# A scaled addition and a quantised MLP's preparation are moved beside the layer norms that precede them

**Trace summary.** One profiled execution on the slowest core, in us unless ns is written; L12 is line 12 of the kernel. 1 busy time (PEld: TensorE's weight loads), 2 busy tenths in 40 slices (PEclk: granted clock), 3 DMA queues, 4 the chain that ended last, 5 costly groups with the idle time before them and its releaser, 6 DMA issues. The chain is left out here.

```text
span 2570.0 us, 32435 instructions
## 1 busy us (share of the span) xinstructions
PE 2131.3 (83%) x10456; PEld 1529.1 (60%) x10456; DVE 1474.4 (57%) x2450; ACT 1049.4 (41%) x2353; POOL 1166.1 (45%) x918
## 2 busy tenths in 40 slices
PE   7897619957999999999877689889996999935996
PEld 5565317735556555565535468745674657725995
DVE  6466404444999999999995645451244236651222
ACT  3213103316888888888863433221121113411221
POOL 1200455541898988989974320031143135423221
PEclk9696759956999999999997579879895979957997
DMA  7003123350111111111110000040122000061112
GB/s 275 11 1 83 45 74 104 103 144 34 39 45 51 50 51 42 43 51 50 51 33 26 1 12 2 16 110 12 35 75 66 1 1 1 1 172 61 37 37 82
DMA packets 74280, 136.71 MB, mean 53 GB/s; under 512 B 13817, under 2 KB 61064, under 8 KB 69189
## 3 DMA queue, kind: packets, MB, share of 16 engines
q1 hardware_dynamic: 60038, 109.12, 14.2%
q0 software_dynamic: 14080, 25.53, 2.9%
HBM read 91.36 MB, written 46.28 MB: 54 GB/s over the span
## 5 line engine op out<-in xcount | busy, mean ns | idle before, releaser
L1969 POOL TENSOR_TENSOR mamba_seen<-mamba_state,mamba_c_all 128x774 f32<-128x774 f32 x256 | 440.9, 1740 | 84.9 <-DVE mamba_state L2266 81.3
L2266 DVE TENSOR_TENSOR_SCAN mamba_state<-mamba_decay,mamba_inject_ps 128x774 f32<-128x774 f32 x256 | 450.0, 1758 | 1.9 <-ACT mamba_decay L2175 1.9
L2049 PE MATMUL mamba_y_ps<-mamba_seen,bimamba_ident 128*128 128x387 f32 x1024 | 376.2, 489 | 1.7 <-POOL mamba_seen L1969 1.5
L2175 ACT ACTIVATE mamba_decay<-mamba_dt,mamba_A 128x256 f32<-128x256 f32 x768 | 329.6, 499 | 10.6 <-DVE mamba_state L2266 9.0
L2252 DVE TENSOR_TENSOR mamba_inject_ps<-mamba_dtu,mamba_b_ps 128x774 f32<-128x774 f32 x256 | 248.1, 969 | 22.7 <-PE mamba_b_ps L2035 13.5
L2049 PEld LDWEIGHTS mamba_y_ps<-mamba_seen,bimamba_ident 128*128 128x128 f32 x1024 | 176.5, 192 | 86.6 <-POOL mamba_seen L1969 4.2
L2964 POOL TENSOR_TENSOR collab_keys<-collab_k_all,collab_mixing 108x1548 f32<-108x1548 f32 (+1 forms) x32 | 89.8, 2827 | 142.6 <-POOLq L67 83.9
L2035 PE MATMUL mamba_b_ps<-mamba_parts,bimamba_sel 128*128 128x258 bf16 x256 | 72.0, 281 | 61.7 <-DVE mamba_inject_ps L2252 58.2
L1509 POOL DMA_INDIRECT geluexp_z<-geluexp_mlp_sent_rows,geluexp_mlp_rows x40 | 53.0, 1326 | 151.7 <-DVE geluexp_mlp_sent_rows L1606 147.3
L1534 PE MATMUL geluexp_mlp_hid_ps<-geluexp_mlp_xt,geluexp_mlp_held 96*128 96x128 f32 x960 | 116.3, 279 | 0.0
L1534 PEld LDWEIGHTS geluexp_mlp_hid_ps<-geluexp_mlp_xt,geluexp_mlp_held 96*128 96x128 f32 x960 | 115.0, 196 | 0.0
(11 more groups left out here) (698 smaller groups left out, 4836.1 us busy)
## 6 DMA issues: line engine op xcount, KB each, us to landing
mamba_c_all<-mamba_c SPq DMA_DIRECT2D x32, 1032.0 KB, 5.5
grouped_xs<-embed_empty SPq DMA_DIRECT2D x1, 7760.0 KB, 27.5
grouped_mlp_rows<-grouped_xs SPq DMA_DIRECT2D x20, 388.0 KB, 3.3
grouped_x_tok<-grouped_z SPq DMA_DIRECT2D x16, 384.0 KB, 6.3
geluexp_up<-in_geluexp_up SPq DMA_DIRECT2D x1, 4608.0 KB, 26.7
geluexp_down<-in_geluexp_down SPq DMA_DIRECT2D x1, 4608.0 KB, 37.2
shared_xs<-embed_empty SPq DMA_DIRECT2D x1, 3880.0 KB, 34.7
geluexp_xs<-embed_empty SPq DMA_DIRECT2D x1, 3880.0 KB, 41.2
```

Of the source, the lines that this page charges most:

```text
L1969: pool.tensor_tensor(seen[:, s % SEEN_BUFS].rearrange("p (c n) -> p c n", c=IC), state[:, s % STATE_BUFS].rearrange("p (c n) -> p c n", c=IC),
L2049: mm = pe.matmul(y_ps[:, i, 0:PART], ident[:], seen[:, s % SEEN_BUFS, i * PART:(i + 1) * PART], start=False, stop=(n == STATES - 1))
L2175: ins = act.activation(decay[:, buf, c, :, a:b], by_item(dt[:, t % 2])[:, c, :, a:b], ACT.Exp, scale=A[:, back(t), c, n:n + 1])
L2266: dve.tensor_tensor_scan(flat[0], flat[1], flat[2], 0.0, ALU.mult, ALU.add).then_inc(sem["scanned"], 1)
```

**Timings so far.**

| what | us |
|---|---|
| time, median of 3 runs (2565.87 to 2571.46) | 2570.25 |
| span of the profiled execution | 2570.0 |
| output norm of the mamba and the scaled addition, 1368 to 1399 of the span | 31.0 |
| norm ahead of the quantised MLP, 1399 to 1424 | 25.0 |
| quantised MLP up to its first up-matmul, 1424.5 to 1439.3 | 14.8 |
| quantised MLP, its six tiles, up to the last addition | 55.7 |

**Task.**

```python
# end of the bidirectional mamba: h = stream, L1_attn = norm of (forward + backward + input), times a gain, plus a bias
h2 = hf + hb + hidden_states
mu = h2.mean(-1, keepdims=True)
var = ((h2 - mu) ** 2).mean(-1, keepdims=True)
h = h + ((h2 - mu) / jnp.sqrt(var + 1e-12) * ln_g + ln_b)

# quantised MLP, on x0 = layernorm(h)
a1, a2 = alpha_a1.mean(), alpha_a2.mean()
xq = round(clip(x0 / a1, -8, 7))
wq1 = round(clip(w1 / alpha_w1[:, None], -8, 7))
x1 = einsum('bsd,hd->bsh', xq, wq1) * alpha_w1 * a1 + b1
x1 = clip(gelu(x1, approximate=False), -10, 10)
hq = round(clip(x1 / a2, -8, 7))
wq2 = round(clip(w2 / alpha_w2[:, None], -8, 7))
h = h + (einsum('bsh,dh->bsd', hq, wq2) * alpha_w2 * a2 + b2)
```

**Modification.**

`layer_norm` takes four functions, one for each of GpSimd, TensorE, ScalarE and VectorE, which it calls once in each of its six steps, at the end of that step's own work (ScalarE and VectorE are called again behind the last step). The scaled addition runs inside the mamba's output norm through them, tile by tile with two buffers, and its own block is gone. The means of the steps, the reciprocals, the scaling of the weights (from VectorE to GpSimd) and the division of the first three input tiles and the rounding of the first run inside the norm ahead of the MLP. `xs` and `xq` have six buffers, and the MLP's block divides and rounds the rest from its start, without waiting for the tiles before.

```diff
-def layer_norm(nc, dram, h, xn, name, prefetch=None, epsilon=1e-5):
+def layer_norm(nc, dram, h, xn, name, prefetch=None, epsilon=1e-5, pool_beside=None, pe_beside=None, act_beside=None,
+               dve_beside=None):
...
@@ -146,6 +147,8 @@
                                        ALU.add).then_inc(squares_ready, 1)
                     if t + 3 < TILES:
                         add(t + 3)
+                    if pool_beside:
+                        pool_beside(pool, t)
 
...
                     variance(t)
                     if t:
                         spread(t - 1)
+                    if pe_beside:
+                        pe_beside(pe, t)
                 spread(TILES - 1)
...
                         square(t + 1)
                     act.wait_ge(var_ready, t + 1)
                     act.activation(std[:, t], var_ps[:, t % 2, 0:PER], ACT.Sqrt, bias=eps[:]).then_inc(std_ready, 1)
+                    if act_beside:
+                        act_beside(act, t, xn_ready)
+                if act_beside:
+                    act_beside(act, TILES, xn_ready)
+                    act_beside(act, TILES + 1, xn_ready)
 
...
                     dve.reciprocal(rstd[:, t], std[:, t]).then_inc(rstd_ready, 1)
                     if t:
                         scale(t - 1)
+                    if dve_beside:
+                        dve_beside(dve, t)
                 scale(TILES - 1)
+                if dve_beside:
+                    dve_beside(dve, TILES)
...
-def add_scaled(nc, h, normed, cols, loaded, count):
-
-    with Stage(nc, "addscaled") as st:
-        scaled = st.sb("scaled", [HALF, 2, T])
-        scaled_ready = st.sem("scaled_ready")
-        with st.block() as block:
-            @block.scalar
-            def _(act):
-                act.wait_ge(loaded, count)
-                for t in range(0, TILES, 2):
-                    for m in range(2):
-                        part = slice(t * TILE, (t + 2) * TILE)
-                        act.activation(scaled[:, m, part], normed[:, m, part], ACT.Identity, bias=cols[:, 1, m:m + 1],
-                                       scale=cols[:, 0, m:m + 1]).then_inc(scaled_ready, 1)
-
-            @block.vector
-            def _(dve):
-                for t in range(0, TILES, 2):
-                    part = slice(t * TILE, (t + 2) * TILE)
-                    dve.wait_ge(scaled_ready, t + 2)
-                    dve.tensor_tensor(h[:, :, part], h[:, :, part], scaled[:, :, part], ALU.add)
-
...
-        layer_norm(nc, dram, mout, xn, "mamba_out_norm", epsilon=1e-12)
-        add_scaled(nc, h, xn, norm_cols, norm_loaded, 16)
+
+        def scale_beside_norm(act, step, xn_ready):
+            t = step - 2
+            if t < 0:
+                return
+            if t == 0:
+                act.wait_ge(norm_loaded, 16)
+            act.wait_ge(xn_ready, t + 1)
+            if t >= 2:
+                act.wait_ge(added_back, t - 1)
+            for m in range(2):
+                act.activation(scaled[:, t % 2, m, :], xn[:, m, t * TILE:(t + 1) * TILE], ACT.Identity,
+                               bias=norm_cols[:, 1, m:m + 1], scale=norm_cols[:, 0, m:m + 1]).then_inc(scaled_ready, 1)
+
+        def add_back(dve, t):
+            part = slice(t * TILE, (t + 1) * TILE)
+            dve.wait_ge(scaled_ready, 2 * t + 2)
+            dve.tensor_tensor(h[:, :, part], h[:, :, part], scaled[:, t % 2], ALU.add).then_inc(added_back, 1)
+
+        def add_beside_norm(dve, step):
+            if step == TILES:
+                for t in range(TILES - 3, TILES):
+                    add_back(dve, t)
+            elif step >= 3:
+                add_back(dve, step - 3)
+
+        layer_norm(nc, dram, mout, xn, "mamba_out_norm", epsilon=1e-12, act_beside=scale_beside_norm,
+                   dve_beside=add_beside_norm)
 
...
-        xs = st.sb("xs", [HALF, 2, 2, TILE])
-        xq = st.sb("xq", [HALF, 2, 2, TILE], BF16)
+        xs = st.sb("xs", [HALF, TILES, 2, TILE])
+        xq = st.sb("xq", [HALF, TILES, 2, TILE], BF16)
...
-        layer_norm(nc, dram, h, xn, "quant_norm", loads)
+        def quantise_input(pool, t):
+            pool.wait_ge(scaled, t + 1)
+            pool.tensor_scalar(xs[:, t], xs[:, t], HIGH, LOW, ALU.min, ALU.max).then_inc(xs_step, 1)
+            pool.wait_ge(xs_step, t + 1)
+            pool.tensor_scalar(xq[:, t], xs[:, t], ROUND, ROUND, ALU.add, ALU.subtract).then_inc(xq_ready, 1)
+
+        def scale_weights_beside_norm(pool, t):
+            if t == 0:
+                pool.memset(ones[:], 1.0).then_inc(ones_ready, 1)
+            if t == TILES - 2:
+                pool.wait_ge(inverse_ready, 4)
+                pool.tensor_tensor(w1[:, 0], w1[:, 0], inv_w1[:], ALU.mult).then_inc(weights_scaled, 1)
+            if t == TILES - 1:
+                pool.tensor_tensor(w1[:, 1], w1[:, 1], inv_w1[:], ALU.mult).then_inc(weights_scaled, 1)
+                quantise_input(pool, 0)
+                pool.wait_ge(inverse_ready, 5)
+                pool.tensor_tensor(w2[:], w2[:], inv_w2[:].unsqueeze(1).broadcast_to([128, K, D]),
+                                   ALU.mult).then_inc(weights_scaled, 1)
+
+        def mean_steps_beside_norm(pe, t):
+            if t != 1:
+                return
+            pe.wait_ge(loaded, 128)
+            pe.wait_ge(ones_ready, 1)
+            for i, steps_in in enumerate((step_a1, step_a2)):
+                n = steps_in[:].shape[1]
+                for j in range(n):
+                    mm = pe.matmul(mean_ps[:, i:i + 1], ones[:], steps_in[:, j:j + 1],
+                                   start=(j == 0), stop=(j == n - 1))
+            mm.then_inc(mean_done, 1)
+
+        def invert_beside_norm(dve, t):
+            if t == 0:
+                dve.wait_ge(loaded, 128)
+            if t < 4:
+                dve.reciprocal(inv_w1[:, t * 192:(t + 1) * 192],
+                               step_w1[:, t * 192:(t + 1) * 192]).then_inc(inverse_ready, 1)
+            if t == 4:
+                dve.reciprocal(inv_w2[:], step_w2[:]).then_inc(inverse_ready, 1)
+            if t == 3:
+                dve.wait_ge(mean_done, 1)
+                dve.tensor_scalar(step_a[:, 0:1], mean_ps[:, 0:1], 1.0 / D, None, ALU.mult).then_inc(step_linked, 1)
+                dve.tensor_scalar(step_a[:, 1:2], mean_ps[:, 1:2], 1.0 / HID, None, ALU.mult).then_inc(step_linked, 1)
+                dve.wait_ge(step_linked, 2)
+                dve.reciprocal(inv_a[:], step_a[:]).then_inc(step_ready, 1)
+
+        def scale_input(act, t):
+            act.activation(xs[:, t], xn[:, :, cols(t)], ACT.Copy, scale=inv_a[0:HALF, 0:1]).then_inc(scaled, 1)
+
+        def scale_input_beside_norm(act, step, xn_ready):
+            if step >= 4 and step - 4 < 3:
+                if step == 4:
+                    act.wait_ge(step_ready, 1)
+                act.wait_ge(xn_ready, step - 3)
+                scale_input(act, step - 4)
+
+        def cols(t):
+            return slice(t * TILE, (t + 1) * TILE)
+
+        layer_norm(nc, dram, h, xn, "quant_norm", loads, pool_beside=scale_weights_beside_norm,
+                   pe_beside=mean_steps_beside_norm, act_beside=scale_input_beside_norm, dve_beside=invert_beside_norm)
         up_ps = st.ps("up_ps", [128, UP, 512])
...
-                pool.memset(ones[:], 1.0).then_inc(sem["ones_ready"], 1)
-                for t in range(TILES):
-                    pool.wait_ge(sem["scaled"], t + 1)
-                    pool.tensor_scalar(xs[:, t % 2], xs[:, t % 2], HIGH, LOW, ALU.min, ALU.max).then_inc(
-                        sem["xs_step"], 1)
-                    pool.wait_ge(sem["xs_step"], t + 1)
-                    if t >= 2:
-                        pool.wait_ge(sem["up_done"], (t - 1) * K)
-                    pool.tensor_scalar(xq[:, t % 2], xs[:, t % 2], ROUND, ROUND, ALU.add, ALU.subtract).then_inc(
-                        sem["xq_ready"], 1)
+                for t in range(1, TILES):
+                    quantise_input(pool, t)
 
...
                 def up(t):
-                    pe.wait_ge(sem["xq_ready"], t + 1)
...
                         for j in range(2):
                             mm = pe.matmul(up_ps[:, index % UP, 0:TILE], w1q[:, j, k * 128:(k + 1) * 128],
-                                           xq[:, t % 2, j, :], start=(j == 0), stop=(j == 1))
+                                           xq[:, t, j, :], start=(j == 0), stop=(j == 1))
                         mm.then_inc(sem["up_done"], 1)
...
-                def scale_input(t):
-                    if t >= 2:
-                        act.wait_ge(sem["xq_ready"], t - 1)
-                    act.activation(xs[:, t % 2], xn[:, :, cols(t)], ACT.Copy, scale=inv_a[0:HALF, 0:1]).then_inc(
-                        sem["scaled"], 1)
-
-                act.wait_ge(sem["step_ready"], 1)
-                scale_input(0)
-                scale_input(1)
+                for t in range(3, TILES):
+                    scale_input(act, t)
```

(71 more changed lines are left out.)

**Effect.** The changed kernel takes 2552.7 us (median of 4 runs, 2547.1 to 2555.7) against 2568.1 us of the kernel before (4 runs, 2565.9 to 2571.5). The profiled execution spans 2553.7 us against 2570.0.

The account below looks back on a forecast made before the run. The prediction took the kernel, where the change acts, to be bound by chains between engines, not by one busy engine. Gains of 3 + 2 + 11 = 16 us gave 2554 us, range 2546 to 2563.

Parts of the forecast that it names:

- the rounding of the MLP's input left the chain of each tile: MLP loop: TensorE waits 3.87 us of a tile for GpSimd's rounded input; early rounding removes this for tiles 2 to 5.
- The scaled addition: Between the mamba's output norm and the next norm: only the last tiles' work stays behind, 3 us gained of 7.5.
- the additions push the norm by 1.3 us: Mamba's output norm: additions run beside it delay its last steps by some 1.3 us.
- The preparation: Ahead of the MLP's first up-matmul: moving means and weight work into the norm gains 2 us.
- TensorE already fills that norm and the means put 4.4 us more into it: Norm ahead of the MLP: moving the means there is not free, 4.4 us more on an already filled TensorE.
- GpSimd's chain ends the norm some 11 us later: Norm ahead of the MLP: GpSimd's work in a row after the last reciprocal, about 11 us, delays the norm's end.
- The loop: The MLP's tiles: with all inputs rounded early, 11 us gained, more if a denser TensorE gets a higher clock.
- 6.5 us a tile with TensorE's clock low: MLP loop: up- and down-matmuls at the same low clock allow about 6.5 us a tile instead of 9.6.
- The way to end slower: Contended GpSimd chain in the norm loses the preparation 10 to 15 us, loop stays rounding-bound: 2577 us; slower given 0.03.
- the sum of 16: Whole kernel: gains of 3 us for the addition, 2 for the preparation and 11 for the loop, giving 2554 us.

**Why the prediction was right.**

The kernel became 0.6% faster, 2552.7 us where 2554 was forecast (2546 to 2563), and the main cause is the one that was forecast: the rounding of the MLP's input left the chain of each tile. Before, TensorE waited 1.5 to 4.0 us in each of tiles 2 to 5 for GpSimd's rounded input. With that part of the change alone, six buffers and no waiting between tiles, the MLP's six tiles took 41.8 us instead of 56.0 and the kernel 0.9949 of the time before. Point by point:

- The scaled addition was to gain 3 us: 3.8 in the profiles, 3.4 to 4 at like clocks, by putting its block back alone. The forecast let the additions push the norm by 1.3 us; from the norm's first instruction to its last tile the norm took 23.1 us instead of 22.8, a push of 0.3 us. The scaling on ScalarE costs 1.24 us a tile in two narrow operations instead of 0.87 in wide ones, and little more than the last tile's is left behind the norm.
- The preparation was to gain 2 us: 3.1, the same with that part alone (kernel at 0.9983 of the time before). Of its steps, that TensorE already fills that norm and the means put 4.4 us more into it held: with the means cut from 4.3 to 0.9 us of TensorE, the stretch fell by 3.4 us. That GpSimd's chain ends the norm some 11 us later did not hold: the chain took its 10.5 us in a row, but the MLP's block began about 7 us later, 32.4 us after the norm's start instead of 25.2. These 7 us are the norm's own steps, lengthened by the means, 4.3 us, and by a wait of 2.5 us for the last squares, which stood behind half a weight on GpSimd; the block's end did not wait for GpSimd's last operation to finish. That operation, 2.62 us, comes back at once as 2.44 us of a VectorE operation of six columns, which needs about 0.2; with it taken off GpSimd the stretch fell by another 1.7 us.
- The loop was to gain 11 us at 6.5 us a tile with TensorE's clock low: 10.5 at 5.7 us a tile, with a mean clock of 0.76 behind the first tile. A tile gained more than forecast, and the last down-matmuls, 3.41 us instead of 1.95, took some of it back, which the forecast did not have. Two rivals were tested. With GpSimd busier in the loop than before, and nobody waiting for it, the six tiles took 46.8 us and not 45.5, so sharing with GpSimd is a small part. With spare matmuls in the old loop's wait the six tiles took 58.3 us at a clock of 0.84 and the kernel 0.9996, so the clock was not what held the old loop.
- The way to end slower, GpSimd's chain at contended rates in the norm, did not show: its round in the norm took 2.52 us, as alone; 3.4 us is seen only behind the norm, beside VectorE's passes.

The forecast summed the three gains. They are not quite independent, which it did not foresee: beside the rounding ahead, at a like clock of 0.94, the preparation is worth 1.9 us (from the norm to the end of the tiles 82.6 us with the rounding ahead alone, 80.7 with both) instead of 3.1, since GpSimd then ends its rounds later in the loop, beside the hidden tiles, and since the last down-matmuls ran slower. The parts alone add up to 21.1 us and gave 17.4 together in the profiles. So it is partly luck that the sum of 16 came out right within 1.5 us: the rounding ahead alone gained 14.2 us, in an execution with the high clock, against the 11 forecast, and that covered what the parts take from each other.

What stays open: one program's six tiles took 45.5 us in one execution and 43.4 in another, with TensorE's granted clock at 0.76 and 0.94. What decides this is not settled; spare matmuls gave 43.3 us at 0.96, no more than the unchanged program reached by itself.

**What to carry to other kernels.**

A per-tile chain through four engines costs its sum, however idle each engine is: where one link depends on nothing in the loop, as an input's rounding does, buffers for all tiles take it out, here 14 us of 56 by that alone. Work moved beside a norm is free only on engines with room there: on TensorE, busy for 22 of 25 us, 3.4 us less work gave 3.4 us back, and GpSimd work that ends late was paid by VectorE behind the block's end. Preparing less is worth as much as hiding it: two wide matmuls instead of ten narrow ones gave 3.4 us where moving the whole preparation beside the norm had given 3.1. With the weights' work laid out by which engine is free, and spare matmuls whose part is not shown, the kernel took 9.4 us less than the changed one.

**What the runs showed of the hardware.**

- A block of this program ends without waiting for GpSimd's last operation: VectorE's first operation of the next block began 0.2 us after that operation had begun, 2.4 us before it ended and 0.4 us after VectorE's own last write. The program opens its blocks with `no_gpsimd_drain=True`; no run shows a block without it.
- Beside GpSimd VectorE's small operation waited for GpSimd's whole operation (2.44 us instead of 0.23), yet the 1.24 us passes over a hidden tile became only 1.67 us while a 3.4 us round ran (2.52 alone), and one pass began and ended inside it before the change (rows below). The first agrees with the lock that the Trainium skill describes in "SBUF — State Buffer", "Who interferes with whom"; the second does not look like a lock held for the full operation. What makes the two cases differ is not shown. The rows of the second are these (timelines of GpSimd and of VectorE, kernel before):

```profile
1460.23 3.37 POOL L2433 TENSOR_SCALAR quant_xq<-quant_xs 96x688 bf16<-96x688 f32 x1
```

```profile
1461.27 1.67 DVE L2558 TENSOR_SCALAR quant_gq<-quant_g 128x2064 bf16<-128x2064 f32 x1
```

- TensorE's clock stayed at 0.50, its lower level, throughout the changed kernel's norm ahead of the MLP, with TensorE busy for 26.9 of the 29.8 us from the norm's first matmul to its last and no wait there above 2.52 us. The same program's later stretch was granted 0.76 in one execution and 0.94 in another.
